# Four moves in an attention-and-filter kernel: two loads and a normalisation to GpSimd, a normalisation in half tiles, a product two steps later

## What was changed

- The windows of steps 2 and 3 are both loaded on GpSimd's queue; SyncE loads none for these steps.
- Tile 2 of the layer-1 normalisation (two halves) moves from ScalarE at step 9 to GpSimd, at 7 by its loop's count, after its loads for step 15.
- The next image's four tiles `xn` are written by ScalarE in eight half tiles at steps 18, 20, ..., 32, where four whole tiles were written at steps 26, 28, 30, 32.
- `pointwise`, which takes the result of the depthwise taps, moves on TensorE from step 32 to 34 (and VectorE's copy of it from 33 to 35), and the turning of the agents from 41 to 42. GpSimd's taps stay at step 24.

```diff
@@ -128,9 +128,17 @@
 RAW = 7
 
 
-LAST_BN_AT, STAT1_AT, NORM1_AT, X2N_AT, TURN1_AT = 1, 2, 3, (9, 10), 11
+LAST_BN_AT, STAT1_AT, NORM1_AT, X2N_AT, X2N_POOL_AT, TURN1_AT = 1, 2, 3, (9, 10), 7, 11
 TURN0_AT = {(5, 3): (0, 1), (6, 1): (2, 3)}
 STORE1_AT, EARLY = (20, 21, 23, 24), 2
+POOL_BOTH = (2, 3)
+
+
+def loads_of(g, pool):
+
+    both = [k % STEPS in POOL_BOTH for k in range(g % RAW, g + 1, RAW)]
+    return len(both) + sum(both) if pool else len(both) - sum(both)
+
 
 LEAD = 8
 
@@ -141,9 +149,9 @@
 RSQRT_PARTS = 12
 NORM_PARTS, NORM_GAPS = RSQRT_PARTS + 4, 3
 BN_AT = (5, 6, 7, 8)
-STAT_AT, NORM_AT, XN_AT = 9, 10, (26, 28, 30, 32)
+STAT_AT, NORM_AT, XN_AT = 9, 10, range(18, 34, 2)
 COLS_AT = {12: (0, 1), 13: (2, 3), 14: (4, 5), 15: (6,)}
-POOLED_AT, MIX_AT, CONV_AT, PW_AT, TURN_AT = 16, 19, 24, 32, 41
+POOLED_AT, MIX_AT, CONV_AT, PW_AT, TURN_AT = 16, 19, 24, 34, 42
 NEXT_ROWS_AT = {0: (0, 1), 4: (2, 3)}
 
 TAP_STEPS = 5
@@ -376,7 +384,7 @@
         qT_ready = sem("qT_ready")
         h1_made, h1_ready, o_made, x2_ready = sem("h1_made"), sem("h1_ready"), sem("o_made"), sem("x2_ready")
         border_zeroed = sem("border_zeroed")
-        x2n_ready = [sem("x2n_ready_act"), sem("x2n_ready_dve")]
+        x2n_ready = [sem("x2n_ready_act"), sem("x2n_ready_dve"), sem("x2n_ready_pool")]
         turn_made, turn_ready = sem("turn_made"), sem("turn_ready")
         block_stored, raw_load = [sem(f"block_stored{q}") for q in range(BLOCKS)], [sem(f"raw_load{k}") for k in range(RAW)]
         raw_load_pool = [sem(f"raw_load_pool{k}") for k in range(RAW)]
@@ -539,8 +547,9 @@
 
             def load_windows(b, s):
 
-                ring_free(sp, b, s)
-                load_window(sp, b, s, 0, raw_load)
+                if s not in POOL_BOTH:
+                    ring_free(sp, b, s)
+                    load_window(sp, b, s, 0, raw_load)
 
             def store(b, pair, half):
 
@@ -874,8 +883,15 @@
                 for step in range(STEPS + LEAD):
                     if step < STEPS:
                         ring_free(pool, b, step)
-                        load_window(pool, b, step, 1, raw_load_pool)
+                        for j in range(step not in POOL_BOTH, 2):
+                            load_window(pool, b, step, j, raw_load_pool)
                     s = step - LEAD
+                    if s == X2N_POOL_AT:
+                        pool.wait_ge(norm1_ready, 2 * b + 2)
+                        pool.wait_ge(turn_made, 2 * BLOCKS * b + BLOCKS)
+                        for half in range(2):
+                            to, of = x2n_part(2, half)
+                            pool.tensor_scalar(to, of, rstd[1][:, 2:3], shift[1][:, 2:3], ALU.mult, ALU.add).then_inc(x2n_ready[2], 1)
                     if not ahead:
                         continue
                     if s in NEXT_ROWS_AT:
@@ -901,11 +917,12 @@
             def copy(out_, in_, scale=1.0):
                 return act.activation(out_, in_, ACT.Copy, scale=scale)
 
-            def norm_x(i, t):
+            def norm_x(i, t, half=None):
 
                 act.wait_ge(norm_ready, i + 1)
-                act.activation(xn[:, t, :], xin[:, t, :], ACT.Identity, scale=rstd[0][:, t:t + 1],
-                               bias=shift[0][:, t:t + 1]).then_inc(xn_ready, 1)
+                cs = slice(0, N) if half is None else slice(HALF * half, HALF * half + HALF)
+                act.activation(xn[:, t, cs], xin[:, t, cs], ACT.Identity, scale=rstd[0][:, t:t + 1],
+                               bias=shift[0][:, t:t + 1]).then_inc(xn_ready, 2 if half is None else 1)
 
             def turn_agents(i):
 
@@ -920,7 +937,7 @@
             def x_split(i, n):
 
                 if n == 0:
-                    act.wait_ge(xn_ready, CT * (i + 1))
+                    act.wait_ge(xn_ready, 2 * CT * (i + 1))
                 if n >= 3:
                     act.wait_ge(sq_made, NT * i + n - 2)
                 copy(ring(n, 0), xn[:, :, token_tile(n)]).then_inc(x_high, 1)
@@ -1095,8 +1112,9 @@
                 def win_copy(s):
 
                     g = STEPS * b + s
-                    for loaded in (raw_load, raw_load_pool):
-                        act.wait_ge(loaded[g % RAW], 16 * (g // RAW + 1))
+                    if loads_of(g, False):
+                        act.wait_ge(raw_load[g % RAW], 16 * loads_of(g, False))
+                    act.wait_ge(raw_load_pool[g % RAW], 16 * loads_of(g, True))
                     if s >= 2:
                         act.wait_ge(up_made, g - 1)
                     copy(win_hi[0:WIN_N, s % 2, :], raw[0:WIN_N, g % RAW, :]).then_inc(win_high, 1)
@@ -1120,16 +1138,11 @@
                         win_copy(s + 2)
                     if s + 1 < STEPS:
                         leaky(s + 1)
-                    if s == X2N_AT[0]:
-                        act.wait_ge(norm1_ready, 2 * b + 2)
-                        act.wait_ge(turn_made, 2 * BLOCKS * b + BLOCKS)
-                        for half in range(2):
-                            x2_norm(2, half)
                     if TURN1_AT <= s < TURN1_AT + BLOCKS:
                         turn_copy(1, s - TURN1_AT)
                     if ahead:
                         if s in XN_AT:
-                            norm_x(b + 1, XN_AT.index(s))
+                            norm_x(b + 1, XN_AT.index(s) // 2, XN_AT.index(s) % 2)
                         if s == TURN_AT:
                             turn_agents(b + 1)
                 if ahead:
@@ -1878,8 +1891,8 @@
                     else:
                         pe.wait_ge(x2_ready, NT * b + q + 1)
                     half = q // 2
-                    for made in x2n_ready:
-                        pe.wait_ge(made, 4 * b + 2 * pair + half + 1)
+                    pe.wait_ge(x2n_ready[2 if pair else 0], 2 * b + half + 1)
+                    pe.wait_ge(x2n_ready[1], 4 * b + 2 * pair + half + 1)
                     for k in range(2):
                         for c in range(2):
                             at = BLOCK_ROWS * W * q + P * k
@@ -1897,7 +1910,7 @@
                     ins.then_inc(qT_made, 1)
 
                 pe.wait_ge(g_low, 8 * b + 4)
-                pe.wait_ge(xn_ready, CT * (b + 1))
+                pe.wait_ge(xn_ready, 2 * CT * (b + 1))
                 for n in range(NT):
                     k_scores(n)
                     if n == 0:
```

## The program it belongs to

```python
# layer 0: agent attention on the group-normalised image, added to x
x = x + _L0_conv_ref(_gn(x), 32, 32, ...)       # q, k, v, pooled 7x7 agents -> depthwise 3x3 -> relu -> pointwise,
                                                # two softmaxes, projection, two-layer MLP, in fp32
# layer 1: anti-aliased leaky ReLU on the group-normalised result, added to x
x = x + _L1_conv_ref(_gn(x), bias, up_filter, down_filter)
#   y = upsample 2x (12 taps); y = clip(leaky(y + bias) * sqrt(2)); down 2x (12 taps)
# x: (16, 512, 32, 32) float32;  _gn: 32 groups, no affine part
```

## Where the time went without the edit

| | before |
|---|---|
| time, median of 3 runs | 536.41 us (535.82 to 541.27) |
| the profiled execution: time, span of its slowest core | 541.39 us, 539.7 us |
| spans of the cores | 530.1 to 539.7 us |
| mean granted clock of TensorE, core by core | 0.956 to 0.974 |
| busy, share of the span: TensorE, VectorE, ScalarE, GpSimd | 90%, 61%, 42%, 38% |
| the chain that ended last: TensorE, VectorE, DMA, GpSimd, ScalarE | 67%, 15%, 6%, 5%, 4% |

### Profiler output for the unedited kernel

The page is one execution under the profiler, slowest core; times in us unless marked ns, Lnnn a source line. Parts: engine busy times, 40 slices in busy tenths (PEclk is TensorE's granted clock), DMA queues, the critical chain, the costliest instruction groups (busy, mean ns, idle before and its releaser), DMA issues.

```text
span 539.7 us, 7801 instructions; the slowest of 8 cores (530.1 to 539.7 us)
## 1 busy us (share of the span) xinstructions
PE 486.3 (90%) x2667; PEld 418.6 (78%) x2667; DVE 328.9 (61%) x726; ACT 227.1 (42%) x398; POOL 204.8 (38%) x326
## 2 busy tenths in 40 slices
PE   0199999888999997999989999987999998989996
PEld 0165899787588886888879999987678886989996
DVE  4682469894532465977854567898442254566774
ACT  0330443473330043466754543364431024487763
POOL 7420056684051037726680033568033004233320
PEclk9988999999999998779987999999999999699998
DMA  7841640920100148546782110000110017447652
GB/s 178 230 137 43 193 149 0 225 49 23 43 16 22 62 112 258 152 125 186 207 256 74 39 40 1 0 2 1 42 40 5 0 40 209 99 144 216 173 147 78
DMA packets 41409, 54.20 MB, mean 100 GB/s; under 512 B 9489, under 2 KB 28109, under 8 KB 41371
## 3 DMA queue, kind: packets, MB, share of 16 engines
q1 hardware_dynamic: 30411, 34.62, 22.1%
q0 software_dynamic: 5760, 10.61, 8.2%
q10 hardware_dynamic: 5200, 8.48, 5.4%
HBM read 40.29 MB, written 11.72 MB: 96 GB/s over the span
## 4 chain that ended last, share of the span: by engine, by line
PE 67%; DVE 15%; DMA 6%; POOL 5%; ACT 4%; issue 3%; SPq 1%; POOLq 0%; DVEq 0%; ACTq 0%
PE psum L1683 65%; DMA reg_a<-grid_scratch 2%; DVE reg_a_r L1480 1%; POOL reg_y L776 1%; DVE reg_f_r L1562 1%; DVE reg_y L1404 1%; DMA xin<-in_x 1%; DVE reg_f_r L440 1%; ACT reg_a L902 1%; PE psum L1886 1%; DVE reg_a L1420 1%; DVE reg_m_r L1480 1%; POOL reg_m L747 1%; DVE x_r L1446 1%; DVE reg_y L1429 1%
## 5 line engine op out<-in xcount | busy, mean ns | idle before, releaser
L481 POOL DMA_DIRECT2D reg_a<-grid_scratch x90 | 54.4, 607 | 144.8 <-DVE reg_f_r L1562 77.2
L1562 DVE TENSOR_TENSOR reg_f_r<-reg_a,reg_f_r 117x512 fp32r<-117x512 f32 x90 | 64.0, 711 | 46.4 <-ACT reg_f_r L902 46.2
L1113 ACT ACTIVATE reg_y<-psum 128x512 f32<-128x512 f32 x90 | 53.7, 597 | 71.8 <-PE psum L1683 71.7
L1683 PEld LDWEIGHTS psum<-op_dn,reg_y 128*128 128x128 f32 x512 | 74.6, 211 | 7.2 <-DVE reg_y L1597 1.1
L1683 PE MATMUL psum<-reg_f_r,op_up 119*128 119x512 f32 x192 | 67.3, 462 | 7.8 <-DVE reg_f_r L1562 7.6
L1683 PE MATMUL psum<-op_dn,reg_y 128*128 128x117 f32 (+5 forms) x512 | 73.9, 292 | 0.0
L902 ACT ACTIVATE reg_f_r<-reg_a 117x512 fp32r<-117x512 f32 (+1 forms) x102 | 63.8, 625 | 15.2 <-DMA reg_a<-grid_scratch 7.7
L1683 PE MATMUL psum<-reg_a_r,reg_f_r 128*128 128x392 f32 x264 | 64.2, 343 | 3.9 <-DVE reg_a_r L1480 2.3
L1683 PEld LDWEIGHTS psum<-reg_a_r,reg_f_r 128*128 128x128 f32 x264 | 47.6, 188 | 5.2 <-issue 4.5
L804 POOL TENSOR_TENSOR reg_a<-reg_a 128x512 f32<-128x512 f32 x16 | 23.8, 1509 | 61.9 <-ACT reg_a L902 58.6
L1683 PEld LDWEIGHTS psum<-reg_f_r,op_up 119*128 119x128 f32 x192 | 35.5, 213 | 14.2 <-DVE reg_f_r L1562 9.3
(11 more groups left out here) (206 smaller groups left out, 956.4 us busy)
## 6 DMA issues: line engine op xcount, KB each, us to landing
reg_a<-grid_scratch SPq DMA_DIRECT2D x64, 117.0 KB
reg_a<-grid_scratch POOLq DMA_DIRECT2D x64, 117.0 KB, 3.8
xin<-in_x SPq DMA_DIRECT2D x8, 512.0 KB, 6.4
grid_scratch<-reg_a SPq DMA_DIRECT2D x32, 128.0 KB, 3.0
out<-x SPq DMA_DIRECT2D x16, 256.0 KB
reg_a<-grid_scratch POOLq DMA_DIRECT2D x26, 110.0 KB, 3.1
reg_a<-grid_scratch SPq DMA_DIRECT2D x26, 110.0 KB
reg_a<-in_x_turned SPq DMA_DIRECT2D x2, 1024.0 KB, 7.4
```

The source lines that it names most:

```text
L481: eng.dma_start(raw[0:rows * cols_, g % RAW, CELL * j:CELL * j + CELL], bass.AP(tensor=grid_dram.tensor, offset=cell(pair, k0, l0), ap=ste ...
L1113: act.activation(ypt[:, s % RING, :], psum[:, 6 + s % 2, :], ACT.Prelu, alpha=SLOPE).then_inc(leaky_ready, 1)
L1562: dve.tensor_tensor(win_lo[0:WIN_N, s % 2, :], raw[0:WIN_N, (STEPS * b + s) % RAW, :], win_hi[0:WIN_N, s % 2, :].bitcast(F32), ALU.subtrac ...
L1683: return pe.matmul(out_, lhsT, rhs, start=start, stop=stop, **kw)
```

## On the chip

Run time went down by 1.7%.

The changed kernel takes 530.25 us (median of 20 runs), the kernel before 540.25 us (median of 20 runs; the 536.41 us known ahead were the first three of them). The ratio is 0.9825 with a 95% interval of 0.9805 to 0.9846: faster by 1.75%, some 9.5 us. The spans of the cores in the profiled execution fell from 530.1 to 539.7 us to 520.6 to 529.2 us, and the granted clock rose from 0.956 to 0.974 to 0.973 to 0.985.

A forecast was written before the change was run, and what follows sets the result against it. TensorE was taken to pace the filter steps, losing time in short waits and low-clock stretches behind them; 1.5 + 0.3 + 1.5 + 1.3 = 4.6 us plus 1 us for the clock, 536.4 - 5.6 = 530.8, predicted 531, range 525 to 538.

The forecast's parts named there:

- the sum: Filter steps: loads 1.5 + 0.3, normalisation 1.5, taps 1.3, together 4.6 us, plus 1 us of clock: 5.6 us.
- 1.3 us for TensorE's wait for the depthwise taps: Pointwise product: moving it two steps later removes TensorE's wait for GpSimd's taps, 1.3 us.
- 1 us in all for the clock: Low-clock stretches behind two waits, 4.1 and 3.6 us lost: part comes back with shorter waits, estimated at 1 us.
- the first and the last of the short waits: TensorE's waits for step 2's windows in the first image, 2.95 us, and for GpSimd's taps, 1.3 us.
- The stretch that it was read from: Behind the wait for the taps: clock at 0.74 for 14 us, 3.6 us lost.
- 1.5 and 0.3 us: Step 2's window loads leave earlier on GpSimd's queue: 1.5 us gained in the first image, 0.3 in the second.
- 1.5 us were predicted in the second image: Normalisation moved to GpSimd no longer delays ScalarE's next copies, for which TensorE waits 1.52 us: 1.5 us gained.
- nothing in the first image, where VectorE sets the pace: Normalisation moved to GpSimd: no gain in the first image, since VectorE is the limit at that point.
- The half tiles: nothing, as said: Next image's half tiles on ScalarE come where TensorE is already the limit: no gain.
- The prediction's way to the other side: GpSimd's additions slow VectorE and its own loads, SyncE's last loads go late: 4 us and more, near 542; slower 0.10.

## Afterwards

### Why the prediction was right, and where its sizes were off

**The outcome and its main cause.** 531 us were predicted and 530.25 measured, faster as forecast. The gain was larger than the sum: 5.6 us predicted, about 9.5 measured. That the time came out so close is luck: the kernel before was also slower over 20 runs (540.25 us) than in the three known ahead (536.41 us), and the two errors cancel. The main cause is the pointwise product two steps later: TensorE no longer waits for the depthwise taps there, its clock no longer falls to half behind the wait, and the four steps around the product take 10.6 to 11.1 us instead of 16.5 to 18.0 on all eight cores. With the product moved alone the kernel before fell from 539.87 to 534.75 us, ratio 0.989 (0.984 to 0.994). With it put back alone into the whole change the kernel took 538.83 us, ratio 0.9995 (0.9956 to 1.0033) to the kernel before, so nothing of the 1.75% was left; that is more than the move gains by itself, since TensorE, earlier at the product with the half tiles, then waits 2.57 us and more, where it waited 1.25 to 1.68 us before. The parts do not add up to the whole.

**The product: right mechanism, the size off by its clock.** The prediction took 1.3 us for TensorE's wait for the depthwise taps, and 1 us in all for the clock that might come back behind the first and the last of the short waits. The four steps around the product shortened by 5.87 us between the slowest cores (16.50 to 10.63). TensorE's busy time in them fell from 14.64 to 10.31 us, 4.3 us, with nearly the same matmuls (74 and 78 records) and the granted clock up from 0.69 to 1.00, that is from half rate for about 10 of the 16.5 us to full rate; the idle time fell from 1.86 to 0.32 us, 1.5 us. The term that was mis-sized is the 1 us for the clock: it measured 4.3 us in this one place. The stretch that it was read from, 283 to 297 us at a clock of 0.74, also begins late: from 280.1 to 290.3 us the clock was at 0.50, which is 5.1 us lost and not 3.6. That the wait is what brings the low clock was shown by leaving out four of the nine taps: with the product at its old step and its operand ready, 7 of 8 cores ran the four steps in 10.2 us at full clock.

**The clock in the second image was left out.** The sum had nothing for the 10 us at half clock at the start of the second image's filter. In the profiled execution before, two of eight cores had them, and these two ended last: 14.55 us for six steps where the others took 10.21, 4.3 us more. They were also the two cores on which ScalarE's copy for step 2 had waited for its load, 0.35 and 0.52 us. After the change no core shows either. But no core of the kernel with the product moved alone shows either, though its loads are still on SyncE, so this was no fixed cost of the kernel before; how much of the 9.5 us it explains is open.

**The loads: the waits went as said, the worth is from times alone.** 1.5 and 0.3 us were predicted from the slowest core. Between the slowest cores the first two steps shortened by 1.62 us in the first image and 0.46 in the second; but only 3 and 2 of 8 cores had such a wait, and the stretch at half clock behind the first image's start stayed as long on most cores. With the two loads alone put back on SyncE the kernel took 535.32 us, ratio 0.9928 (0.9877 to 0.9979), so they are worth about 1% beside the rest. Why that much is open: the waits came back in its profile, but the low clock in the second image did not. The clock has a part in it: in the timed executions the slowest core's mean granted clock was 0.968 with the loads put back and 0.974 with the whole change (medians), some 3 us over 530, an estimate; in which steps it fell was not traced there.

**The normalised tile: it nets to nothing.** 1.5 us were predicted in the second image and nothing in the first. In the second, between the slowest cores, the three steps around it gave 1.13 us and the 33 behind them took 0.49 back, 0.64 us net; as a mean of all eight cores these 36 steps went from 61.7 to 60.2 us, the 1.5 us predicted. In the first, steps 2 to 18 went from 37.4 to 38.9 us, also as a mean, and took it back. There GpSimd's two instructions take 3.15 us, and two short instructions of VectorE beside them, one of which feeds TensorE, are held until GpSimd's end (0.83 us where 0.16 before); TensorE's idle time in steps 10 to 18 grew from 1.0 to 2.0 us. With this part alone undone the kernel ran as fast within some 4 us, ratio 0.9833 (0.9757 to 0.9909). The step "nothing in the first image, where VectorE sets the pace" failed: it is VectorE that GpSimd held up.

**The half tiles: nothing, as said.** Steps 18 to 26 took 0.96 us more, steps 26 to 32 1.09 us less. With whole tiles back the ratio was 0.9861 (0.9784 to 0.9937), not to be told from 0.9825. Whether they steady the clock is not shown: with the product moved alone, under whole tiles, four cores kept a shorter fall behind it, but with whole tiles put back into the change no core did.

**The feared side effect was there and stayed small.** The prediction's way to the other side was a late issue by SyncE, which waits for the product ahead of its last loads. It happens: in the changed kernel's profile core 3 spent 8.4 us in steps 40 to 44 instead of 6.7 to 7.5, with 1.4 us of idle time, and with the product moved alone one core took 10.39 us there with the clock down to 0.84. With the product back at its old step these steps took 7.2 us on all eight cores, as in the kernel before. In the changed kernel it took a part of the gain from a few cores, not the 4 us and more that the prediction feared for the end; that it can cost so much shows in one execution with the loads put back, where one core took 13.17 us there at a clock of 0.67.

### What to carry to other kernels

A short wait of TensorE is priced with the stretch of granted clock behind it: here a wait of 1.27 us stood ahead of some 10 us at half rate (16.5 us at a mean of 0.69), and moving the product alone two steps later was worth 5.1 us (539.87 to 534.75), four times the wait. Compare the same step on all cores before adding up: a stall that only two of eight cores have can still set the time, since the slowest core is what counts, and it may be gone in the next execution. Taking work off one engine is worth little when the engine that gets it is slower at it and holds up a third, as GpSimd held up VectorE here.

### What the runs showed of the hardware

The clock fell behind waits that were short by themselves. In the kernel before TensorE had been idle for 1.1 us of the 12 us of steps 26-32 (0.9 to 1.4 over the cores), then stood for 1.27 us (1.25 to 1.68), and the next 10 us and more were at half clock on all cores. In the changed kernel, with 0.7 us idle in steps 26-32 and 0.3 to 0.8 in steps 32-36, it stayed at 1.00 on all eight. In between it went both ways: with the product moved alone, 1.1 to 1.3 us idle in each of the two stretches, it fell for a shorter time on four cores of eight; with whole tiles put back into the change, 1.0 to 1.6 us in each, on none. Idle time alone does not settle it: with the normalisation back on ScalarE one core fell for 3.4 us after 0.7 and 0.3 us. The Trainium skill, TensorE: Matmul & The Clock Gate, Part 1: The HAM clock gate, says that the clock has a half and a full rate, 1.2 and 2.4 GHz, and that lack of activity brings the lower one; in these steps the trace's granted clock is either 0.50 or 1.00, and the same three matmuls took 1.63 us and 0.96 us, 1.7 times as long at the lower one and not twice.

GpSimd's normalisation of a 128x512 half tile took 1.8 and 2.9 us in the second image (4.71 for both) and 1.96 and 1.20 in the first (3.15 for both; core 5), where ScalarE's took 1.3 each. In the second image VectorE's instruction of the same kind beside it stretched from 0.88 to 1.54 us; another, inside GpSimd's second instruction, kept its 0.78. The row on core 0 before, then two on core 5 after:

```profile
475.56 0.88 DVE L1552 TENSOR_SCALAR reg_a<-x,small 128x512 f32<-128x512 f32 x1
...
464.96 0.78 DVE L1565 TENSOR_SCALAR reg_a<-x,small 128x512 f32<-128x512 f32 x1
...
466.58 1.54 DVE L1565 TENSOR_SCALAR reg_a<-x,small 128x512 f32<-128x512 f32 x1
```

In the first image two short instructions of VectorE, of two inputs each, took 0.51 and 0.83 us instead of 0.16, and on all eight cores they ended within 0.02 us of the end of GpSimd's instruction beside them. The second of them stands ahead of a matmul, and TensorE's wait there grew from 0.15 to 1.18 us. Core 5 before, then core 5 after:

```profile
230.18 0.16 DVE L1196 TENSOR_TENSOR small<-stat 128x4 f32<-128x4 f32 x1
...
230.68 0.36 PE L1683 MATMUL psum<-stat,gmean 128*128 128x8 f32 x2 [0.15 <-DVE stat L1197]
...
228.67 3.15 POOL L894 TENSOR_SCALAR reg_a<-x,small 128x512 f32<-128x512 f32 x2 [0.72 <-DVE small L1243]
...
230.13 0.51 DVE L423 TENSOR_TENSOR idle<-ident 128x1 f32<-128x1 f32 x1
...
231.01 0.83 DVE L1209 TENSOR_TENSOR small<-stat 128x4 f32<-128x4 f32 x1
...
232.19 0.47 PE L1696 MATMUL psum<-stat,gmean 128*128 128x8 f32 x2 [1.18 <-DVE stat L1210]
```

The Trainium skill, SBUF — State Buffer, section Who interferes with whom, says that VectorE and GpSimd share a pair of ports, and that in some of VectorE's instructions one of the two then waits for the other's whole instruction. That VectorE's short instructions end with GpSimd's, and that GpSimd's own second half took 1.20 us in one image and 2.9 in the other, agrees with it, though no run here separated the port from other causes.
